# Expert feed-forward in units of 256 to 512 tokens, with stationary weights and routing in two groups

## The chip, the cores and the metric

One core of a Trainium2 chip runs the whole kernel in one launch. The metric is device time in microseconds (us), as the median of several executions. The page and the rows below come from one execution under the hardware profiler. The engines are PE (TensorE; PEld are its weight loads), DVE (VectorE), ACT (ScalarE), POOL (GpSimd) and SP (SyncE, which here only issues DMAs).

## The reference

2048 tokens of 512 numbers (4 sequences of 512) go through a masked cross-attention and then through a mixture of 8 experts, of which each token uses two.

```python
    x = x + _L0_xattn_ref(_layernorm(x, axis=-1), ctx_2048, mask_BxS2_bk0)
    x = x + _L0_ffn_ref(_layernorm(x, axis=-1), L0_ffn_router_weight, L0_ffn_w_in, L0_ffn_w_out, L0_ffn_bias)
    # attention: softmax over 512 memory tokens of q k / sqrt(512), masked, times the memory tokens
    # experts, x here the normalised rows:
        logits = (x @ router_weight.T).astype(jnp.float32)
        top_vals, top_idx = jax.lax.top_k(logits, TOP_K)          # 2 of 8
        top_gates = jax.nn.softmax(top_vals, axis=1).astype(x.dtype)
        def expert_step(acc, ew):
            wi, wo, g = ew                                        # wi (2048, 512), wo (512, 1024)
            h = x @ wi.T
            a, b = jnp.split(h, 2, axis=-1)
            o = jax.nn.silu(a) * b @ wo.T
            return (acc + g[:, None] * o, None)
```

The kernels compute only the two chosen experts of a token, so 4096 pairs of token and expert. With the reference's inputs the experts 0 to 7 get 557, 582, 342, 411, 801, 614, 495 and 294 tokens (the reference's own routing, evaluated on its inputs).

## The kernel before

Every large product is made in three passes of a rounded high part and a low part of both operands (`PASSES`: high x high, high x low, low x high). So each operand is split before use: ACT copies it into the rounded form (high), and DVE or POOL subtract that from the original (low).

**Attention.** Four batches of 4 tiles of 128 tokens; batch 0, a loop over 1 and 2, batch 3 written out. `slot(b, j)` on each engine is one tile. PE alternates `rows_turn` (4 transposes), `scores` (13 matmuls), `probs_turn` (4 transposes) and `read` (12 matmuls). In slot 3 of each batch PE also turns the second layer norm's rows of the batch before and makes the router's logits.

**Routing.** After the last logits, DVE alone picks the two best experts for all 16 tiles at once (`pick`), PE counts places with matmuls by a triangle of ones (L598 to L600), DVE builds one-hot tables (L1113 to L1122) and PE sums them (L606). The result is a list of tiles of 128 places, ordered by expert, and a plan with one entry for each tile. `keep_clock` on PE is idle work.

**Experts.** A loop over up to 39 tiles of which the live ones work. For a tile, `gather` (POOL, L412) fetches 128 rows by an indirect DMA, `x_turn` transposes them, `up(t, c)` (L626) makes 12 matmuls for each of 4 chunks with the *token rows stationary* and 512 columns of w_in moving. ACT and DVE make silu(a) * b, `g_turn` transposes it back (2 transposes a chunk), and `down(t, c)` (L644) makes 6 matmuls with the transposed product stationary and 512 columns of w_out moving. DVE scales by the gate (L1188), and POOL adds 128 rows into the output by an indirect accumulating DMA (L458), each after the landing of the last (`y_added`). When the next tile belongs to another expert, its weights, loaded by SP into `raw_in` and `raw_out` an expert ahead, are split chunk by chunk: ACT high parts, DVE the low part of w_in (L1162), POOL that of w_out (L396).

The order on each engine is as written in its block; semaphores alone tie the engines together. PE's order in a tile is:

```python
                up(t, 1)
                g_turn(t, 0)
                ...
                down(t, 2)
                g_turn(t, 3)
                up(t + 1, 0)
                down(t, 3)
```

Of the kernel before, what the change touches and what calls it, by code (L numbers as in the profile page):

```python
# [17 lines left out]
P = 128  # L18
F32 = mybir.dt.float32
# [16 lines left out]
def xattn_moe_kernel(nc, x, ctx_rows, ctx_cols, mask, router_cols, w_in, w_out, bias, out):  # L36
# [12 lines left out]
    SLOT_TILES = (TOP_K * T - E) // P + E  # L49
    SLOTS_T = SLOT_TILES + 2 + SLOT_TILES % 2  # L50
# [4 lines left out]
    xn_dram = nc.dram_tensor("xn_rows", (T, D), F32, kind="Internal").ap()  # L55

    with ExitStack() as ctx:
# [15 lines left out]
        rows = sb("rows", [P, 2, D])  # L73
        rowsT = [sb(f"rowsT{i}", [P, 2, KD, P], F32R) for i in range(2)]
        work = sb("work", [P, 2, D])
        probs = sb("probs", [P, 2, D])
        gT = [sb(f"gT{i}", [P, 2, KS, P], F32R) for i in range(2)]
# [12 lines left out]
        gates = sb("gates", [P, TOP_K, TT])  # L90
        marks = sb("marks", [P, 3, TOP_K, TT], F32R)
        spare_f = sb("spare_f", [P, SLOTS_T])
        gate_of = sb("gate_of", [P, SLOTS_T])
        token_of = sb("token_of", [P, SLOTS_T], I32)
        target_of = sb("target_of", [P, SLOTS_T], I32)
        idx, idx_to = sb("idx", [P, 1], I32), sb("idx_to", [P, 1], I32)
        plan = sb("plan", [1, 4, SLOTS_T], I32)
        nxt = sb("nxt", [1, SLOTS_T], I32)
        in_use = sb("in_use", [1, 1], I32)
        sink_act, sink_dve, sink_pool = (sb(f"sink_{e}", [P, 2 * CHUNKS]) for e in ("act", "dve", "pool"))  # L100

        gate_in, gate_out = sb("gate_in", [P, TT]), sb("gate_out", [P, TT])
        slots, slots_i = sb("slots", [P, TOP_K, TT]), sb("slots_i", [P, TOP_K, TT], I32)

        places, places_i = sb("places", [P, 2, TOP_K, TT]), sb("places_i", [P, 2, TOP_K, TT], I32)
        lane_ids = sb("lane_ids", [P, P])
        falling = sb("falling", [P, E])
        tile_starts = sb("tile_starts", [P, TT])
        token_ids = sb("token_ids", [P, TT])
        spare_row = sb("spare_row", [P, 1])  # L110
        not_first = sb("not_first", [P, E, TT])
# [3 lines left out]
        wout_flat = wout[:].rearrange("p h c w -> p (h c w)")  # L115
        CTXW = 2 * 2 * KD * M
# [11 lines left out]
        silus = [work[:, 0, i * CG:(i + 1) * CG] for i in range(2)]  # L128
        gated = [work[:, 1, i * CG:(i + 1) * CG] for i in range(2)]

        hot = wout_flat
        CT = TOP_K * TT
# [25 lines left out]
        b_scores = bank[2:4]  # L158
        b_rows2T = [bank[1], bank[5]]

        b_h = bank[0:4]
        b_gT = bank[4:6]
        b_xT, b_y = bank[6:8]

# [1089 lines left out]
```

## Time and profile before

| | |
|---|---|
| median of 3 executions | 861.13 us (861.1, 861.13, 863.52) |
| span of the profiled execution, first to last instruction | 860.2 us |
| around the span (median less span; the profiled execution's own time is not listed apart) | 0.9 us |
| first expert matmul | 201.60 us |
| last expert matmul ends | 847.0 us |
| PE busy | 802.8 us (93%) |
| DVE, ACT, POOL busy | 396.0, 318.6, 323.7 us |

The span falls into attention (0 to about 150 us), routing (about 150 to 201 us), experts (201 to 847 us) and an end of 13.2 us. A group of timeline rows starts at its first number and its second number is the time until the last of the group ends; matmuls of one group overlap in their records, so the pace of matmuls is read from the distance between the starts of groups.

### The profile page before, as it was taken

The page shows a single profiled execution, that of the slowest core. Times are in us where ns is not written, and L with a number is a line of the kernel's source. Part 1 is how long each engine was busy: PE and PEld are TensorE (multiplying, and loading weights), DVE is VectorE, ACT ScalarE, POOL GpSimd, SP SyncE. Part 2 cuts the span into 40 slices and gives each one's busy share as a digit, 9 for nine tenths or more (in the row PEclk, how much of TensorE's full clock was granted, in tenths as well). Part 3 has the DMA queues.
Part 4 walks back from the last instruction along what each step waited for, and adds up shares of the span by engine and source line. Part 5 has one row for each costly group of instructions (what it writes and reads, how often), then busy time and mean ns, then how long its engine had stood idle before and what let it go on. Part 6 is the DMA issues. An engine that isn't in the chain of part 4 may idle for free.

```text
span 860.2 us, 17726 instructions
## 1 busy us (share of the span) xinstructions
PE 802.8 (93%) x3892; PEld 659.5 (77%) x3893; DVE 396.0 (46%) x826; ACT 318.6 (37%) x780; POOL 323.7 (38%) x371
## 2 busy tenths in 40 slices
PE   5899999349999999999999999999999999999993
PEld 5778788248888888888888888888888888888882
DVE  4786774995222723263452272222362227226321
ACT  3555647203222622262352262222352226226321
POOL 4335253724112551246272254112173126414621
PEclk9999999759999999999999999999999999999997
DMA  8523453403611281119145128111136122811211
GB/s 279 182 90 131 156 214 123 171 0 106 250 24 24 72 286 32 24 24 329 24 178 176 26 85 279 24 24 28 33 134 219 24 32 92 267 24 24 36 25 24
DMA packets 28512, 92.48 MB, mean 108 GB/s; under 512 B 3344, under 2 KB 3344, under 8 KB 24400
## 3 DMA queue, kind: packets, MB, share of 16 engines
q1 hardware_dynamic: 19104, 68.44, 21.6%
q0 software_dynamic: 9392, 23.86, 13.1%
q8 instruction: 6, 0.10, 0.0%
q14 instruction: 10, 0.08, 0.0%
HBM read 262.95 MB, written 18.09 MB: 327 GB/s over the span
## 4 chain that ended last, share of the span: by engine, by line
PE 85%; DVE 6%; issue 2%; POOL 1%; ACT 0%; DVEq 0%; ACTq 0%; POOLq 0%
PE bank L626 46%; PE bank L644 23%; PE bank L484 7%; PE bank L526 4%; PE bank L509 3%; PE bank L541 1%; DVE work L1070 1%; POOL wout L422 1%; DVE bn L890 0%; DVE resid L964 0%; PE bank L606 0%; DVE bn L968 0%; DVE probs L1152 0%; DVE rows L925 0%; DVE wout L1113 0%
## 5 line engine op out<-in xcount | busy, mean ns | idle before, releaser
L626 PE MATMUL bank<-win,rowsT 128*128 128x512 f32 x1740 | 430.4, 397 | 0.9 <-DVE rowsT L1170 0.9
L626 PEld LDWEIGHTS bank<-win,rowsT 128*128 128x128 f32 x1740 | 318.5, 188 | 64.2 <-DVE rowsT L1170 1.1
L644 PE MATMUL bank<-wout,gT 128*128 128x512 f32 x864 | 222.4, 399 | 0.0
L1176 DVE TENSOR_TENSOR work<-bank,work 128x256 f32<-128x256 f32 x145 | 61.3, 423 | 282.4 <-ACT work L826 277.3
L644 PEld LDWEIGHTS bank<-wout,gT 128*128 128x128 f32 x864 | 154.1, 188 | 33.1 <-DVE gT L1180 6.0
L826 ACT ACTIVATE work<-bank 128x256 f32<-128x256 f32 x145 | 56.0, 386 | 321.1 <-PE bank L626 321.1
L407 POOL COPY sink_pool<-ones 128x1 f32<-128x1 f32 x119 | 21.9, 188 | 284.7 <-ACT sink_act L811 280.8
L396 POOL TENSOR_TENSOR wout<-raw_out,wout 128x1024 fp32r<-128x1024 f32 x30 | 94.0, 3150 | 33.3 <-ACT wout L756 28.4
L1180 DVE TENSOR_TENSOR gT<-bank,gT 128x256 fp32r<-128x256 f32 x144 | 60.0, 417 | 60.4 <-ACT gT L831 60.4
L1162 DVE TENSOR_TENSOR win<-raw_in,win 128x2048 fp32r<-128x2048 f32 x28 | 72.7, 2596 | 22.7 <-ACT win L756 22.7
L831 ACT ACTIVATE gT<-bank 128x256 fp32r<-128x256 f32 x144 | 54.9, 381 | 71.5 <-PE bank L484 71.5
L458 POOL DMA_INDIRECT out<-probs,idx_to x36 | 57.4, 1595 | 55.1 <-DVE probs L1188 48.8
L352 POOL TENSOR_TENSOR win<-raw_in,win 128x512 f32 (+1 forms) x30 | 39.3, 1336 | 62.6 <-ACT win L685 62.5
L756 ACT ACTIVATE win<-raw_in 128x2048 fp32r<-128x2048 f32 x32 | 61.3, 1916 | 3.0 <-issue 3.0
L484 PE MATMUL bank<-ident,work 128*128 128x128 f32 x288 | 54.7, 271 | 0.0
L484 PEld LDWEIGHTS bank<-ident,work 128*128 128x128 f32 x288 | 40.0, 139 | 18.8
L412 POOL DMA_INDIRECT rows<-xn_rows,idx x38 | 38.3, 1009 | 33.1 <-POOL idx L447 30.8
L526 PE MATMUL bank<-win,wout 128*128 128x512 f32 (+1 forms) x192 | 49.7, 409 | 0.1
L811 ACT COPY sink_act<-ones 128x1 f32<-128x1 f32 x239 | 38.8, 190 | 26.3 <-issue 23.6
L509 PE MATMUL bank<-win,rowsT 128*128 128x512 f32 (+1 forms) x192 | 47.6, 397 | 0.0
L484 PE MATMUL bank<-ident,rows 128*128 128x128 f32 x220 | 33.9, 277 | 9.7 <-DVE rows L925 4.6
L509 PEld LDWEIGHTS bank<-win,rowsT 128*128 128x128 f32 x192 | 36.9, 192 | 7.8
(149 smaller groups left out, 632.2 us busy)
## 6 DMA issues: line engine op xcount, KB each, us to landing
raw_in<-w_in SPq DMA_DIRECT2D x152, 1024.0 KB
raw_out<-w_out SPq DMA_DIRECT2D x152, 512.0 KB
raw_in<-ctx_cols SPq DMA_DIRECT2D x4, 1024.0 KB, 5.4
raw_in<-ctx_rows SPq DMA_DIRECT2D x4, 1024.0 KB, 6.3
out<-resid POOLq DMA_DIRECT2D x4, 1024.0 KB, 5.1
xn_rows<-raw_out SPq DMA_DIRECT2D x14, 256.0 KB, 2.1
resid<-x SPq DMA_DIRECT2D x1, 2048.0 KB, 11.5
resid<-x SPq DMA_DIRECT2D x2, 512.0 KB, 3.8
```

Of the source, the lines that this page charges most:

```text
L396: return pool.tensor_tensor(wout[:, LO, c, :], raw_out[:, c, :], wout[:, HI, c, :], ALU.subtract)
L458: pool.indirect_dma_start(out, bass.IndirectOffsetOnAxis(idx_to[:], 0), probs[:, 0, :], None, compute_op=ALU.add).then_inc(y_added, 16)
L484: mm = pe.transpose(dst[:, k * P:(k + 1) * P], src[:, k * P:(k + 1) * P], ident[:])
L509: mm = pe.matmul(b_scores[j % 2][:], rowsT[j % 2][:, s, k, :], ctx_part(par, 0, v, k), start=False, stop=(m == 3 * KD))
L526: mm = pe.matmul(b_read[:], probsT[j % 2][:, s, k, :], ctx_part(par, 1, v, k), start=(m == 0), stop=(m == 3 * KM - 1))
L626: mm = pe.matmul(b_h[c][:], rowsT[0][:, s, k, :], win[:, v, c, k * CF:(k + 1) * CF], start=(m == 0), stop=(m == 3 * KD - 1))
L644: mm = pe.matmul(b_y[:], gT[c % 2][:, s, k, :], wout[:, v, c, k * D:(k + 1) * D], start=(c == 0 and m == 0), stop=(c == CHUNKS - 1 and m = ...
L756: return act.activation(dst[:, HI, c, :], raw[:, c, :], ACT.Copy)
L826: act.activation(silus[c % 2], b_h[c][:, 0:CG], ACT.Silu).then_inc(silu_done, 1)
L1162: dve.tensor_tensor(win[:, LO, c, :], raw_in[:, c, :], win[:, HI, c, :], ALU.subtract).then_inc(win_ready[c], 1)
L1176: dve.tensor_tensor(gated[c % 2], b_h[c][:, CG:CF], silus[c % 2], ALU.mult).then_inc(g_done, 1)
L1180: dve.tensor_tensor(gT[c % 2][:, LO, :, :].rearrange("p k q -> p (k q)"), b_gT[c % 2][:, 0:CG], gT[c % 2][:, HI, :, :].rearrange("p k q -> ...
```

## The change

The experts' stage is written anew, the routing is cut in two, and buffers are laid over others to make room.

**Units.** Work is planned in units of one expert with 4 to 8 blocks of 64 places (256 to 512 tokens). The weights are now stationary (128 columns of w_in) and the transposed tokens move (256 to 512 columns). The product comes out already transposed, so `g_turn` is gone. `down` keeps the product stationary and 512 columns of w_out moving, per 128 tokens. PE has one copy of the body for each of the five sizes; the plan's word for a unit selects it. Four tiles of rows are always gathered and transposed, and four are always added to the output, the unused ones into spare rows.

```diff
+            def up(u, p, blocks, e):
+                c, s = divmod(p, KS)
+                pe.wait_ge(xT_ready, NP * u + NP)
...
+                cols = blocks * BLOCK
+                for half in range(2):
+                    m = 0
+                    for k in range(KD):
+                        at_f = k * CF + half * CG + s * P
+                        for v, w in PASSES:
+                            mm = pe.matmul(b_h[p % 2][half][:, 0:cols], win[:, w, c, at_f:at_f + P], xT[:, v, k, 0:cols],
+                                           start=(m == 0), stop=(m == 3 * KD - 1))
...
+            def down(u, p, blocks, e):
...
+                for j in range(tiles):
...
+                    lanes = min(P, blocks * BLOCK - j * P)
+                    for m, (v, w) in enumerate(PASSES):
+                        mm = pe.matmul(b_y[j][0:lanes, :], gT[p % 2][:, v, j * P:j * P + lanes], wout[:, w, c, s * D:(s + 1) * D],
+                                       start=(p == 0 and m == 0), stop=(p == FB - 1 and m == 2))
...
+            def last_part(u, blocks, e):
+                x_turn(u + 1, js=range(2))
+                down(u, FB - 2, blocks, e)
+                x_turn(u + 1, js=range(2, NP))
+                down(u, FB - 1, blocks, e)
+
+            def unit(u, blocks, e):
+                for p in range(FB):
+                    up(u, p, blocks, e)
+                    if 0 < p < FB - 1:
+                        down(u, p - 1, blocks, e)
+                last_part(u, blocks, e)
```

POOL's and DVE's parts of a unit (`turn`: the next unit has another expert, whose weights are split in this one, in pieces of 512 columns; experts follow each other from 0 to 7, all loaded):

```diff
+            def add_y(u, tiles):
+                for j in range(tiles):
+                    pool.wait_ge(y_added, 16 * (NP * u + NP - tiles + j))
+                    pool.sem_inc(order, 1)
+                    pool.wait_ge(y_copied, NP * u + NP - tiles + j + 1)
+                    pool.sem_inc(order, 1)
+                    pool.indirect_dma_start(out, bass.IndirectOffsetOnAxis(idx_to[:, j:j + 1], 0), y_rows[:, j, :], None,
+                                            compute_op=ALU.add).then_inc(y_added, 16)
...
+            def unit(u, e, turn):
+                gates_in(u, e)
+                for p in range(FB):
+                    product(u, p)
+                    g_lo(u, p)
+                    if turn and p >= KS:
+                        for i in range(2):
+                            win_lo(p // KS - 1, p % KS * 2 + i, e + 1)
+                x_lo(u + 1)
+                if turn:
+                    for i in range(4):
+                        win_lo(CHUNKS - 1, i, e + 1)
+                y_out(u)
```

**Routing in two groups.** The tokens of batches 0 and 1 are routed on DVE and PE within batch 3 of the attention. Unit 0, the lead, takes 256 tokens of expert 0 out of them, and its order is written out: between its parts DVE routes the second group and makes the plan of the other units.

```diff
+                if last and j == 0:
+                    route_pick(0)
+                if last and j == 1:
+                    route_slots(0)
+                    route_hot(0, 0)
+                if last and j == 2:
+                    route_hot(0, 1)
+                    route_gates(0)
...
+            first_win_lo(2, 1)
+            route_pick(1)
+            product(0, 2, NL)
+            g_lo(0, 2, NL)
+            route_slots(1)
+            product(0, 3, NL)
+            g_lo(0, 3, NL)
+            route_hot(1, 0)
+            route_hot(1, 1)
+            product(0, 4, NL)
+            g_lo(0, 4, NL)
+            route_gates(1)
+            route_tokens()
+            first_win_lo(3, 0)
...
+            plan_experts()
+            product(0, 6, NL)
+            g_lo(0, 6, NL)
+            plan_units()
+            product(0, 7, NL)
+            g_lo(0, 7, NL)
+            x_lo(1)
+            plan_sizes()
+            plan_words()
```

`plan_experts`, `plan_units`, `plan_sizes` and `plan_words` are 17, 11, 15 and 6 small dependent operations. The gates now travel as 8 more numbers of each stored row. By the plan's arithmetic the counts above give these units (expert: blocks): lead 4, 0: 5, 1: 4 and 6, 2: 6, 3: 7, 4: 8 and 5, 5: 4 and 6, 6: 8, 7: 5. Of 12 units three have 4 blocks, three 5, three 6, one 7 and two 8.

**Layer norm.** `1/sqrt` by ACT's Sqrt and DVE's reciprocal becomes Ln and Exp(-0.5 y) on ACT, of the same table as the softmax's Exp, with three DVE steps in place of five.

The order on PE, in the loop over tiles before: the body of one tile, from its first `up` to the loop's jump (the wait and register rows between are left out).

```order
L626 MATMUL bank<-win,rowsT 128x512 x12
L484 MATMUL bank<-ident,work 128x128 x2
L626 MATMUL bank<-win,rowsT 128x512 x12
L484 MATMUL bank<-ident,work 128x128 x2
L644 MATMUL bank<-wout,gT 128x512 x6
...
L484 MATMUL bank<-ident,rows 128x128 x4
...
L644 MATMUL bank<-wout,gT 128x512 x6
L670 UNCONDITIONAL_BRANCH
L668 REGISTER_ALU
L668 COMPARE_AND_BRANCH
```

And the last part of a unit of 4 blocks in the new loop, the fifth of the five bodies (L723 is `up`, L743 is `down`, L580 with resid the transposes of the next unit's rows).

```order
L723 MATMUL bank<-turned,win 128x256 x24
L704 ISA
L707 ISA
L580 MATMUL bank<-ident,resid 128x128 x8
L743 MATMUL bank<-wout,turned 128x512 x6
L707 REGISTER_ALU
L580 MATMUL bank<-ident,resid 128x128 x8
L743 MATMUL bank<-wout,turned 128x512 x6
L812 UNCONDITIONAL_BRANCH
L809 UNCONDITIONAL_BRANCH
L802 UNCONDITIONAL_BRANCH
L797 UNCONDITIONAL_BRANCH
```

Eight such groups of 24 make a body, and the loop's five bodies hold 304, 304, 280, 280 and 256 matmuls where the one before held 84. The 2-wide transposes of the product are gone.

On DVE, what stands in slot 2 of batch 3 between the step before and the next tile's row maximum; L1188 and L1191 are the one-hot tables, L1196 to L1205 the gates of the first group.

```order
L1128 BN_STATS bn<-resid 128x6
L1131 BN_AGGR mvs<-bn 128x2
L1188 TENSOR_TENSOR wout<-resid,lane_ids 128x1024
L1191 TENSOR_SCALAR wout<-lane_ids,resid,token_ids 128x128 x8
L1196 TENSOR_SCALAR resid<-gate_out 128x8
L1197 RECIPROCAL gates<-resid 128x8
L1198 TENSOR_TENSOR gates<-gates,gate_out 128x8
L1199 TENSOR_TENSOR resid<-resid,gates 128x64
L1200 TENSOR_TENSOR resid<-resid,gates 128x64
L1201 TENSOR_TENSOR resid<-resid 128x8x8
L1204 TENSOR_SCALAR taken<-taken 128x1
```

In the same place of the kernel before, from the scaling of the row to the next row's low part of the probabilities:

```order
L961 TENSOR_TENSOR smax<-smax,valid 128x1
L964 SCALAR_TENSOR_TENSOR resid<-bank,smax,resid 128x512
L968 BN_STATS bn<-resid 128x6
L971 BN_AGGR mvs<-bn 128x2
L947 TENSOR_REDUCE smax<-bank 128x1
L949 TENSOR_SCALAR smax<-smax 128x1
L953 TENSOR_TENSOR wout<-bank,wout 128x512
```

There the row maximum (L947, needed by the softmax) stood directly behind the step; the routing stood behind slot 3 and the tail of the attention. Now 18 operations stand ahead of it.

## Rows read from the trace of the kernel before

**Rows 1.** Busy time in stretches (last columns: granted clock, DMA share, GB/s).

```profile
107.00:141.00 34.00, 33.41 (x193) 28.36 (x190) 22.32 (x51) 18.77 (x33) 16.87 (x14) 1.00 0.47 187
149.00:201.00 52.00, 23.84 (x143) 22.27 (x141) 45.37 (x72) 12.73 (x18) 25.58 (x12) 0.64 0.22 76
201.00:847.00 646.00, 645.40 (x3036) 525.24 (x3036) 246.82 (x509) 223.20 (x618) 232.53 (x291) 1.00 0.33 97
184.00:188.00 4.00, 3.64 (x16) 3.49 (x16) 3.97 (x3) 0.00 (x0) 1.07 (x1) 0.50 0.00 0
```

**Rows 2.** PE's timeline within one tile (start us, length us, engine, line).

```profile
506.48 1.52 PE L644 MATMUL bank<-wout,gT 128*128 128x512 f32 x6
507.84 2.89 PE L626 MATMUL bank<-win,rowsT 128*128 128x512 f32 x12
510.56 0.38 PE L484 MATMUL bank<-ident,work 128*128 128x128 f32 x2
...
515.14 0.60 PE L484 MATMUL bank<-ident,rows 128*128 128x128 f32 x4
...
518.34 0.38 PE L484 MATMUL bank<-ident,work 128*128 128x128 f32 x2
```

**Rows 3.** PE's timeline: the narrowest matmuls at full clock, and narrow ones at half.

```profile
150.27 1.84 PE L541 MATMUL bank<-router,raw_out 128*128 128x8 f32 x16
184.08 3.64 PE L606 MATMUL bank<-wout 128*128 128x126 f32 x16 [9.37 <-POOL wout L422]
```

**Rows 4.** DVE, groups by shape: low parts, products, and small operations.

```profile
L1162 DVE TENSOR_TENSOR win<-raw_in,win 128x2048 fp32r<-128x2048 f32 x28 | 72.7, 2596 | 22.7 <-ACT win L756 22.7
L1176 DVE TENSOR_TENSOR work<-bank,work 128x256 f32<-128x256 f32 x145 | 61.3, 423 | 282.4 <-ACT work L826 277.3 <-issue 5.0
L1170 DVE TENSOR_TENSOR rowsT<-bank,rowsT 128x512 fp32r<-128x512 f32 x37 | 25.6, 692 | 0.6 <-ACT rowsT L821 0.3
```

**Rows 5.** Timeline of the routing on DVE and POOL.

```profile
140.65 0.17 DVE L900 TENSOR_SCALAR ve<-mvs 128x2 f32<-128x2 f32 x1
...
161.41 0.29 DVE L1073 TENSOR_TENSOR work<-falling,rows 128x128 f32<-128x128 f32 x1
...
162.26 8.95 POOL L392 TENSOR_TENSOR win<-raw_in,win 128x2048 fp32r<-128x2048 f32 x2
162.46 8.91 DVE L1070 TENSOR_TENSOR work<-work,rows 128x128 f32<-128x128 f32 x1
...
177.36 0.18 DVE L1104 CAST slots_i<-slots 128x32 int32<-128x32 f32 x1
177.58 0.18 DVE L1105 TENSOR_SCALAR places_i<-slots_i 128x32 int32<-128x32 int32 x1
...
178.11 2.29 DVE L1113 TENSOR_TENSOR wout<-places,lane_ids 128x2048 fp32r<-128x2048 f32 x1
```

**Rows 6.** Timeline at the end of the experts.

```profile
845.48 1.52 PE L644 MATMUL bank<-wout,gT 128*128 128x512 f32 x6
...
847.34 0.75 DVE L1188 TENSOR_SCALAR probs<-bank,gate_of 128x512 f32<-128x512 f32 x1 [0.74 <-PE bank L644]
...
848.94 1.59 POOL L458 DMA_INDIRECT out<-probs,idx_to  x1 [1.74 <-DVE probs L1188]
```

**Rows 7.** DMA issues: KB each, median us from issue to landing.

```profile
xn_rows<-raw_out SPq DMA_DIRECT2D x14, 256.0 KB, 2.1
...
rows<-xn_rows,idx POOLq DMA_INDIRECT x38, 3.4
out<-probs,idx_to POOLq DMA_INDIRECT x36, 4.9
```

**Rows 8.** The page: the DMA queue that loads PE's instructions (packets, MB, share).

```profile
q8 instruction: 6, 0.10, 0.0%
```

**Rows 9.** ACT and POOL, groups by shape.

```profile
L821 ACT ACTIVATE rowsT<-bank 128x512 fp32r<-128x512 f32 x37 | 22.4, 605 | 0.0
...
L352 POOL TENSOR_TENSOR win<-raw_in,win 128x512 f32 x16 | 20.3, 1293 | 38.2 <-ACT win L685 38.2
```

More of the change, by code:

```diff
@@ L72, in xattn_moe_kernel @@
         raw_out = sb("raw_out", [P, CHUNKS, WO])
[L73 to L77, printed above, removed]
+        turned = sb("turned", [P, 2 * KD * NQ + 2 * 2 * NQ], F32R)
         ident = sb("ident", [P, P])
@@ L668, in _ @@
-            with pe.Fori(0, SLOT_TILES) as t:
-                live = pe.snap(pe.value_load(plan[0:1, 3, bass.ds(t, 1)], min_val=0, max_val=1))
-                with pe.If(live != 0):
-                    tile(t)
+            up(0, 2, 4, 0)
+            down(0, 1, 4, 0)
+            rank(1)
+            up(0, 3, 4, 0)
+            down(0, 2, 4, 0)
+            up(0, 4, 4, 0)
+            down(0, 3, 4, 0)
+            table(1)
+            up(0, 5, 4, 0)
+            down(0, 4, 4, 0)
+            up(0, 6, 4, 0)
@@ L743, in slot @@
                 exps(n, j)
+                if last and j == 1:
+                    gate_exps(0)
                 if not first and j == 2:
@@ L868, in _ @@
-            for c in range(CHUNKS - 1):
-                split(1, c, 1, changed)
-            with act.Fori(0, SLOT_TILES) as t:
-                live = act.snap(act.value_load(plan[0:1, 3, bass.ds(t, 1)], min_val=0, max_val=1))
-                with act.If(live != 0):
-                    tile(t)
+            g_hi(0, 0, NL)
+            first_win_hi(2)
+            silu(0, 1, NL)
+            rows2_copy(B - 1, 2, tail=True)
+            rows2_copy(B - 1, 3, tail=True)
+            g_hi(0, 1, NL)
@@ new lines, in plan_words @@
+            def plan_words():
+                step(dve.scalar_tensor_tensor(out=word, in0=place, scalar=8.0, in1=expert, op0=ALU.mult, op1=ALU.add))
+                step(dve.tensor_scalar(size, size, 4.0, None, ALU.add))
+                step(dve.scalar_tensor_tensor(out=word, in0=word, scalar=8.0, in1=size, op0=ALU.mult, op1=ALU.add))
+                step(dve.scalar_tensor_tensor(out=word, in0=word, scalar=2.0, in1=is_turn, op0=ALU.mult, op1=ALU.add))
+                step(dve.scalar_tensor_tensor(out=plan[:], in0=word, scalar=2.0, in1=is_live, op0=ALU.mult, op1=ALU.add))
+                dve.tensor_copy(in_use[:], ends[:, E - 1:E]).then_inc(plan_ready, 1)
@@ new lines, in y_out, with col_of @@
+            def y_out(u, tiles=NP):
+                for j in range(tiles):
+                    dve.wait_ge(y_done, NP * u + NP - tiles + j + 1)
+                    if j == 0 and tiles == NP:
+                        dve.wait_ge(y_added, 16 * NP * u)
+                    dve.sem_inc(order, 1)
+                    at_u = col_of(NP * u + j)
+                    dve.tensor_scalar(y_rows[:, j, :], b_y[j][:], at_u, None, ALU.mult).then_inc(y_copied, 1)
+            def col_of(i):
+                return gate_of[:, i:i + 1] if isinstance(i, int) else gate_of[:, bass.ds(i, 1)]
```

1092 lines of the change are left out of this document (624 added, 468 removed).

## The prediction, made before the changed kernel ran

> **What bounds the kernel now.** I read the page's busy times first, then the stretches, then PE's timeline inside one tile, then the routing and the end. The page has PE busy 93% of the span. The stretch from 201 to 847 us shows PE busy 645.4 of 646.0 us at full clock, with DVE, ACT and POOL each under 40% [rows 1]: the 36 tiles are bound by PE and by nothing else. Between 149 and 201 us PE is busy 23.8 of 52 us, much of it idle work, while DVE is busy 45.4: the routing is a chain on DVE that nothing covers. Behind the last matmul come 13.2 us of scaling, one add of 4.9 us and the closing [rows 6, 7].
>
> A tile's price from starts of groups [rows 2]: 12 matmuls of 512 columns from 507.84 to 510.56, 0.227 each; `down`'s 6 from 506.48 to 507.84, 0.227 too. Four transposes and 12 matmuls take 3.20 us (515.14 to 518.34), so 0.12 a transpose. A tile is 72 x 0.227 + 12 x 0.12 = 17.8 us; 36 of them and one group of 12 give 643, against 646 seen.
>
> **PE's work in the new experts' stage.** 512 columns at 2.4 GHz (granted clock 1.00 in these stretches) are 0.213 us, so 0.014 us lie around each matmul. I price a matmul of N moving columns at N/2.4 GHz + 0.014: 0.121 (256), 0.147 (320), 0.174 (384), 0.201 (448) and 0.227 us (512). The trace has no 256-column matmul. From below: 16 records of 8 columns take 1.84 us, 0.115 each, whatever their width [rows 3]; that is the price of the weight load, and 0.121 lies just above it. From above: 0.227, that of 512 columns. Between them speaks the 126-column row at half clock (1.2 GHz, the 0.50 of rows 2): 3.64 us for 16, 0.228 each [rows 3], about twice 0.115. With a load behind the streaming it would be 0.105 + 0.23 = 0.335. Load and streaming overlap, the longer of them decides, and I take the formula.
>
> Ups are 192 per unit: 192 x (3 x 0.121 + 3 x 0.147 + 3 x 0.174 + 0.201 + 2 x 0.227) = 380.4 us, against 36 x 48 x 0.227 = 392.3 before. Downs stay at 36 tiles of 24, 196.1 us (a half tile still moves 512 columns). Transposes fall from 36 x 12 to 200 (8, then 16 for each of 12 gathers), 24 us for 52. PE's work is 600.5 us for 641: the change takes only 40 us off PE itself. The larger part must come from covering the routing.
>
> **Batch 3 of the attention.** DVE is busy 22.3 of 34 us in batch 3 [rows 1]. Into slots 0 to 2 go the first pick (14 operations of 64 numbers, 0.24 each by the 0.29 of 128 numbers [rows 5]: 3.4), slots (8 x 0.22: 1.8), one-hots (1024 numbers are half of 2.29 us; 8 of 128 at 0.25; twice: 6.3) and gates (8 x 0.2: 1.6), together 13.1 us, in line ahead of the row maximum and the rows' low parts that PE waits for. A slot is 6.6 us of PE and some 5 of DVE, so three slots hide about 5, and one tile of slack on PE some more. I take 6 us of delay, between 0 and 13. With 16 narrow matmuls for the table (1.8), DVE's L900 at 140.65 [rows 5] moves to 148.5.
>
> **The lead unit.** PE's share is 37.0 us (192 x 0.121 + 48 x 0.227 + 24 x 0.12), plus some 10 of the attention's rest and the router. DVE has in its queue, from 148.5 until the plan is ready: roots 2.6; last low part of the probabilities 0.7; 8 halves of w_in's low parts at 1.3 (half of 2.6 [rows 4]) 10.4; two residual tiles at 2.2 (three operations of 512 numbers at 0.69 and small ones), 4.4; six low parts of rows at 0.69, 4.1; 8 products and 8 low parts at 0.42, 6.7; pick 3.4, slots 1.8, one-hots 6.3, gates and tokens 2.2; 49 planner steps at 0.21 (the pitch from L1104 to L1105 [rows 5]) 10.3. That is 52.9 us, more than PE's 47, so DVE is the bound here. Waits: each low part waits for ACT's copy between (less than the 0.6 of 512 numbers [rows 9]: 8 x 0.5 = 4), PE's first up, logits and ranks 5. And POOL holds DVE: L1070 took 8.91 us for 0.29 while POOL's 8.95 ran [rows 5]. POOL has here 12 pieces of 1.3 us [rows 9], 16 us; I charge 4, between 0 and 16. So 66 us: the plan is ready at 214.5, 13 us later than the first expert matmul before, with 2 of the 36 tiles' worth done.
>
> **Units 1 to 11.** 600.5 - 37.0 = 563.5 us of PE. At a boundary, PE ends the last up, turns two tiles (1.0), down 6 (1.4 to 2.7), turns two (1.0), down 7, and then needs the low part of the fourth tile: ACT and DVE have it 1.3 us behind its transposes if not late. With down 7 at 1.4 (4 blocks) to 2.7 us that is 0 to 1 us short, more where ACT still splits weights. Then come the instructions. Before, 36 jumps back cost nothing (0.6 us idle in all [rows 1]), with a body of 84 matmuls. Now the bodies hold 256 to 304, five stand in a row, and each unit jumps over some of them and back past all.
>
> [...]
>
> By this trace I price one fetch at the 2.1 us of a plain DMA [rows 7], and 0 to 2 of them at a boundary, partly under down 7. I take 1.8 us a boundary for all of it: 20 us, between 3 and 60.
>
> POOL is not late: four adds in series are 4 x 5.05 = 20.2 us (4.9 to landing [rows 7] and a hand-over), the gather behind them 8 more, in a smallest unit of 36 us; a turn delays them by some 4. Within a unit one part (an up and a down) lasts PE 4.2 us or more; ACT has five operations at 0.6 for it at most [rows 9], DVE four at 0.69 [rows 4].
>
> **The end.** The last unit adds four tiles one behind another, the fourth into spare rows. From the last matmul: 1.1 us until the first scaled tile is there (its 0.75, behind the low parts of a dead next unit), 20.2 for the adds, and 6.4 as from the landing (848.94 + 4.9) to 860.2 before. 27.7 us for 13.2: I take 28.
>
> **Small edits.** Ln and Exp in place of Sqrt drop ten table loads on ACT, at 0 (ACT's slack in the attention hides them), between -3 and 0. The 8 gate columns are nothing beside 512. [...]
>
> **The sum.** 214.5 + 563.5 + 20 + 28 = 826 us of span for 860.2; with the 0.9 around it 827, against the median 861.1.
>
> [...]
>
> **The rivals.**
>
> (a) *Each boundary costs a full refill.* For it: no row shows a jump to code not held. Against: only 0 to 2 fetches, and down 7 covers 1.4 to 2.7 us. Two fetches of 2.1 and some 2 of loading and deciding the word, less a cover of 1.2, are 5 us at 11 boundaries: 55 for 20, so 862, about the same as before. [...]
>
> (b) *Stationary weights lay the load bare.* Every up costs 0.2 us or more whatever its width, as a load of 0.115 that begins only when the stream is through (0.107 + 0.115 at 256). All 2304 ups then cost some 0.227: 523 us for 380, so 970 us. The change is slower than before from a mean of 0.181 on in place of 0.165 (the 37 us of gain over 2304 matmuls are 0.016). Against it stands the 126-column row; for it, that all fast rows of before have 512 columns to hide in. This is the slower side.
>
> (c) *The lead is quick.* POOL and ACT cost nothing and batch 3 hides its routing: 214.5 - 15, and boundaries of 0.7: 827 - 15 - 12 = 800.
>
> (d) *The lead is slow.* POOL holds DVE for its whole 16 us and batch 3 pays all 13: 827 + 19 = 846.
>
> (e) *It doesn't do what it says.* With other counts the units change: one more tile costs 5.4 us of down and up to 5 of up. The 36 adds of before [rows 7] match the counts, so this is nearly excluded.
>
> **Chances.** Forecast 0.55 (its own range 810 to 840), (c) 0.15, (d) 0.13, (a) 0.11, (b) 0.05, else 0.01. The range 796 to 859 leaves out 0.07 at (b) and the upper half of (a) and some 0.08 below (c). About 0.3% (2.6 us) is what a measurement of this kernel can tell from no change. Half of (a) falls on the slower side or within: faster 0.88, same 0.03, slower 0.09.
>
> **What would show it.** Up groups of 24 at 256 columns every 2.9 us and at 512 every 5.4; above 4.8 at 256 it is (b). The first group of unit 1 near 215 us, with the planner's last operation on DVE just ahead of it; 202 or less is (c), 230 or more (d). Idle time on PE between the last down of a unit and the next up of 1 to 3 us, put down to DVE's last low part or to nothing; 5 or more is (a). Four adds spaced 5 us at the end, last matmul near 798. The prediction is wrong if PE idles inside units, where I have none, or if batch 3 ends more than 13 us late.

## The result: 1008.5 us for a forecast of 827

| | before | after |
|---|---|---|
| device time, median | 861.1 us | 1008.5 us (1005.7 to 1010.7) |
| profiled span | 860.2 us | 1007.2 us |
| instruction fetches (q8) | 6 | 100 |

The ratio is 1.170, 95% interval 1.167 to 1.174. The change is slower, by 147 us; the prediction had said 827 us, range 796 to 859. These are the lines of the page of the changed kernel that answer to those read before: totals by engine, the 40 slices (25 us each), the instruction queue, the chain by engine, and the two costly groups of matmuls (L723 is the first product, L743 the second).

```profile
PE 781.1 (78%) x4172; PEld 690.2 (69%) x4173; DVE 422.1 (42%) x809; ACT 311.9 (31%) x568; POOL 288.9 (29%) x282
...
PE   6999989865936859559589769989187596998970
...
PEclk9999888997977969879889979999689798998995
...
q8 instruction: 100, 1.64, 0.8%
...
PE 64%; issue 19%; DVE 9%; DMA 2%; ACT 2%; DVEq 0%; POOL 0%; ACTq 0%; POOLq 0%; SPq 0%
...
L723 PE MATMUL bank<-turned,win 128*128 128x256 f32 (+4 forms) x2304 | 417.2, 340 | 167.0 <-issue 167.0
...
L743 PE MATMUL bank<-wout,turned 128*128 128x512 f32 (+1 forms) x864 | 216.7, 395 | 1.2 <-ACT raw_out L875 0.9
```

PE was one solid row of nines in the experts before (its row of that page, slices of 21.5 us):

```profile
PE   5899999349999999999999999999999999999993
```

Now its row is broken at most changes of unit, and the clock's row with it. The instruction queue had 6 packets before [rows 8] and has 100. The loss has one name: 167.0 us of idle time ahead of L723, all put down to "issue", which is time in which the engine waited for nothing that the profile shows. The waits of the changed kernel (us in total, times, longest) say how often:

```profile
PE bank L723 <- issue: 167.0, 11, 24.9
```

Eleven waits, one ahead of each of the units 1 to 11, from 3.4 to 24.9 us long. PE's timeline around one of them, and the stretches of the gap itself and behind it (columns as in [rows 1]):

```profile
282.62 1.04 PE L580 MATMUL bank<-ident,resid 128*128 128x128 f32 x8
283.42 2.31 PE L743 MATMUL bank<-wout,turned 128*128 128x512 f32 x9
310.21 7.41 PE L723 MATMUL bank<-turned,win 128*128 128x256 f32 x48 [24.48 <-issue]
```

```profile
285.70:310.20 24.50, 0.02 (x1) 0.00 (x0) 6.07 (x10) 2.84 (x6) 9.37 (x9) 0.58 0.57 154
310.20:323.00 12.80, 12.79 (x84) 12.31 (x85) 3.46 (x5) 3.13 (x6) 6.40 (x9) 0.87 0.48 107
323.00:340.00 17.00, 17.00 (x122) 15.98 (x121) 5.53 (x8) 4.88 (x9) 0.00 (x0) 1.00 0.01 3
```

For 24.5 us no engine has much to do (DVE 6.1, ACT 2.8, POOL 9.4). The granted clock is 1.00 in the first 3.8 us of the gap and 0.50 from 289.5 us on (the window's mean is 0.58), and it stays at 0.50 until 313.4, 3.2 us into the next unit; from there it is 1.00. The matmuls of 256 columns start 0.213 us apart in this run at 0.50, for 0.120 at 1.00, so part of the gap is paid twice. Behind the eleven gaps the clock stays at 0.50 for 3.1 to 6.0 us. PE's branches are not among its matmuls but in its sequencer's records, which began the first branch 1.4 to 3.6 us before the last matmul ended at the boundaries of units 2 to 11. What the sequencer did stands in these records, which the views leave out because branches are not busy time:

```
branch records of PE's sequencer at a boundary, ns; "exit" is the jump out of a body, "way back" the loop's
        PE idle   begun before the last matmul ended   begun in the gap
unit 2  24.5 us   exit L810 3375                       way back L795 5587, tests L800 5753, L803 4791, L810 5007
unit 3  16.0 us   way back L795 3303                   tests L800 4155, L803 78, L804 4247
unit 4  22.2 us   exit L803 3339                       way back L795 5284, tests L800 6123, L803 78, L804 4627
unit 6  15.6 us   exit L804 4117                       exit L803 4533, way back L795 7516, test L800 66
unit 7   3.9 us   exit L800 185, way back L795 226,    none
                  tests L800 208, L803 3692
```

The test for a live unit (L797, 75 ns) is left out. The short records, 66 to 235 ns in this run, are called branches to code at hand here; the long ones took 3.3 to 7.5 us, 32 of them by the start of unit 11, 4.6 in the mean. What a long one waits for stands in the records of the instruction queue (q8): within each long record start one or two of its packets (the fetches of this text), 16 KB each and 0.9 to 2.2 us long, and within none of the short ones. The q8 line for the time of unit 2's way back alone (286.3 to 292.0 us), and for its whole gap:

```profile
q8 instruction: 2, 0.03, 4.5%
```

```profile
q8 instruction: 8, 0.13, 3.5%
```

So the jumps fetch code. A boundary has up to five such jumps. The one that begins while the last matmuls still run is hidden in whole or in part, and one to four fall on an empty engine, except at units 7 and 11, where the single long one is cut short by the matmuls too.

**Where the 181 us over the forecast are.** The first unit of the plan starts at 236.7 instead of 214.5 (+22, of which the version without jumps below keeps 10.4). The eleven units take 738.0 us instead of the 583.5 forecast with their boundaries (+154.5). The end takes 32.5 instead of 28 (+4.5). Together 181; 826 + 181 is the span of 1007.

### The profile page after: what moved, and what is told of

It reads as the page before. It is cut to its first block, busy times and chain, and to the rows that moved or that the text cites. A ratio compares the mean times of both kernels' runs of the same rounds, so it can differ in the third digit from the quotient of the medians.

```text
span 1007.2 us, 14141 instructions
## 1 busy us (share of the span) xinstructions
PE 781.1 (78%) x4172; PEld 690.2 (69%) x4173; DVE 422.1 (42%) x809; ACT 311.9 (31%) x568; POOL 288.9 (29%) x282
## 4 chain that ended last, share of the span: by engine, by line
PE 64%; issue 19%; DVE 9%; DMA 2%; ACT 2%; DVEq 0%; POOL 0%; ACTq 0%; POOLq 0%; SPq 0%
PE bank L723 39%; PE bank L743 16%; PE bank L622 3%; PE bank L580 2%; PE bank L605 2%; DVE turned L1367 2%; DMA out<-resid,idx_to 1%; PE bank L637 1%; DVE resid L1383 1%; PE bank L686 1%; DVE resid L1124 1%; DVE bn L1128 0%; DVE wout L1191 0%; DVE bn L1052 0%; DVE turned L1191 0%
## 5 line engine op out<-in xcount | busy, mean ns | idle before, releaser
L723 PE MATMUL bank<-turned,win 128*128 128x256 f32 (+4 forms) x2304 | 417.2, 340 | 167.0 <-issue 167.0
L723 PEld LDWEIGHTS bank<-turned,win 128*128 128x128 f32 x2304 | 387.1, 200 | 196.6 <-issue 171.9
L1383 DVE TENSOR_TENSOR resid<-bank,resid 128x512 f32<-128x512 f32 (+1 forms) x96 | 64.2, 669 | 426.3 <-PE bank L723 424.4
L743 PE MATMUL bank<-wout,turned 128*128 128x512 f32 (+1 forms) x864 | 216.7, 395 | 1.2 <-ACT raw_out L875 0.9
L743 PEld LDWEIGHTS bank<-wout,turned 128*128 128x128 f32 (+1 forms) x864 | 153.2, 182 | 34.7 <-ACT raw_out L875 1.3
L475 POOL TENSOR_TENSOR wout<-raw_out,wout 128x512 fp32r<-128x512 f32 x64 | 87.8, 1383 | 267.9 <-ACT wout L977 245.1
L499 POOL DMA_INDIRECT out<-resid,idx_to x46 | 72.4, 1574 | 304.9 <-DMA out<-resid,idx_to 146.1
L1387 DVE TENSOR_TENSOR turned<-resid,turned 128x512 fp32r<-128x512 f32 (+1 forms) x96 | 64.6, 673 | 71.6 <-ACT turned L960 71.6
L1361 DVE TENSOR_TENSOR win<-raw_in,win 128x512 fp32r<-128x512 f32 x112 | 71.7, 688 | 0.0
L967 ACT ACTIVATE win<-raw_in 128x512 fp32r<-128x512 f32 x112 | 63.1, 622 | 0.0
```

The costliest lines, as they stand in the source:

```text
L475: pool.tensor_tensor(wout[:, LO, c, half], raw_out[:, c, half], wout[:, HI, c, half], ALU.subtract).then_inc(wout_ready[c], 1)
L499: pool.indirect_dma_start(out, bass.IndirectOffsetOnAxis(idx_to[:, j:j + 1], 0), y_rows[:, j, :], None, compute_op=ALU.add).then_inc(y_add ...
L723: mm = pe.matmul(b_h[p % 2][half][:, 0:cols], win[:, w, c, at_f:at_f + P], xT[:, v, k, 0:cols], start=(m == 0), stop=(m == 3 * KD - 1))
L743: mm = pe.matmul(b_y[j][0:lanes, :], gT[p % 2][:, v, j * P:j * P + lanes], wout[:, w, c, s * D:(s + 1) * D], start=(p == 0 and m == 0), st ...
L967: act.activation(win[:, HI, c, of], raw_in[:, c, of], ACT.Copy).then_inc(win_hi[c], 1)
L1361: dve.tensor_tensor(win[:, LO, c, of], raw_in[:, c, of], win[:, HI, c, of], ALU.subtract).then_inc(win_ready[c], 1)
```

## Experiments

All were timed beside the kernel before (861.5 to 861.7 us there). Wherever an edit is "PE's loop", the other engines are as in the changed kernel.

**1. No jumps at all.** PE's eleven units are written out in the order of this input's plan; nothing is read or tested. It fits this routing alone.

```diff
-            with pe.Fori(1, UNITS) as u:
-                now = unit_word(pe, u)
-                ...
+            for u, (e, blocks) in enumerate(((0, 5), (1, 4), (1, 6), (2, 6), (3, 7), (4, 8), (4, 5), (5, 4), (5, 6), (6, 8), (7, 5)), 1):
+                unit(u, blocks, e)
```

> The units' order stands written out on PE for this input's routing (eleven units in a row, no loop, no word of the plan read on PE); all else as in the changed kernel. It is right for this input alone. Theory A, jumps of PE to code that is not held cost 3 to 8 us each: the 11 idle stretches before units (169 us) shrink to 1 us or less each and the half-clock stretches behind them (about 20 us) go with them: 1008 - 169 - 20 + 5 = 824 us. Rival B, the volume of code (some 600 instructions a unit must be loaded, jumps or not): gaps of 10 us and more stay, 950 to 1000 us. Rival C, data (gathered rows, DVE's low parts, the adds) come late: gaps stay as they are, 1005 us.

Measured 839.3 us, ratio 0.975 (0.973 to 0.978). The same matmuls, in the same order, on the same data, and 169 us less. Rivals B (the volume of code) and C (late data) are out, as their gaps of 10 us and more are gone. It is 15 us over the 824 of theory A. The page and the waits of this kernel:

```profile
PE 761.7 (91%) x4172; PEld 672.1 (80%) x4172; DVE 429.1 (51%) x809; ACT 311.6 (37%) x568; POOL 292.0 (35%) x282
...
PE   5899988988699899999999999999899999999940
...
q8 instruction: 33, 0.54, 0.3%
```

```profile
PE bank L743 <- DVE turned L1367: 4.7, 3, 2.2
PE bank L723 <- DVE in_use L1326: 4.3, 1, 4.3
PE bank L723 <- DVE turned L1347: 3.6, 7, 0.6
```

No wait for "issue" is left at L723. 33 fetches of 16 KB stand in the long straight program, one every 14 to 31 us between 228 and 795 us, each 0.9 to 1.4 us long, and no idle time of PE is put down to "issue" at a product. Seven of the boundaries still cost 0.4 to 0.6 us, waiting for the low part of the fourth tile. These small waits on data, which the jumps had covered, are a large part of the 15 us: 7.9 ahead of L723 (4.3 of it for the plan) and 5.5 ahead of L743, where 5 in all was expected.

**2. One body, always 8 blocks.** Loop and word stay, all tests of the size go.

```diff
-                    with pe.If(bit_2 != 0):
-                        unit(u, 8, e)
-                    with pe.Else():
-                        ...
+                    unit(u, 8, e)
```

> One body of 8 blocks for every unit in the loop on PE (up always moves 512 columns), word, live test and jump back remain, the size is not looked at. PE's work per unit is then 192 x 0.227 + 96 x 0.227 + 1.9 = 67.3 us, 740 for eleven. Theory A: the body (304 matmuls) stays held, gaps are 1 us or less: 220 + 740 + 5 + 32 = 997 us, with fetches of PE's queue near 10. Rival B (volume loaded for every unit): gaps of 8 to 15 us, 1090 to 1160. Rival D, reading and testing the word itself costs: two tests and a load at 5 us, gaps of 10 us, 1107 us.

Measured 1000.5 us, ratio 1.163 (1.159 to 1.168). A unit takes 67.1 us, the next follows with no gap, and there are 10 fetches. This clears the loop, the word's load and the way back over a body of 304 matmuls: once the body has run, the gaps are 0.0 us. Theory A's 997 us is met.

**3. Two bodies, 8 and 6 blocks.**

```diff
+                    with pe.If(pe.snap(bit_2 | (bit_0 & bit_1)) != 0):
+                        unit(u, 8, e)
+                    with pe.Else():
+                        unit(u, 6, e)
```

> Two bodies, 8 blocks (for sizes 7 and 8) and 6 (for 4, 5, 6), 584 matmuls in the loop. PE's work: 3 x 67.3 + 8 x 51.7 = 615 us. Theory A: both are held, gaps about 1 us: 220 + 615 + 8 + 32 = 875 us. Rival B (volume): gaps of 8 to 15, 960 to 1030. Rival D (cost of each test): three tests, gaps of 10 to 15, 1000.

Measured 896.5 us, ratio 1.040 (1.037 to 1.043). 584 matmuls of code are held: 16 fetches, and after each body has run once the gaps are 0.1 to 1.0 us. I expected 875. The first unit starts at 230.8 where I had 220, after a wait of 11.2 us in which the plan also becomes ready, and the first entry into the body of 8 costs 3.9; the units behind these two waits run 2.8 and 1.6 us longer than others of their width, the first with the granted clock at 0.50 for its first 6.1 us, the second from 0.5 to 3.9 us behind its start.

**4. Three bodies, 8, 6 and 4 blocks** (one more `If` inside the `Else`, with `unit(u, 4, e)`).

> Three bodies, 8, 6 and 4 blocks, 840 matmuls in the loop, some 1730 instructions. PE's work: 3 x 67.3 + 6 x 51.7 + 2 x 36 = 584 us. Theory A with all three held: 220 + 584 + 10 + 32 = 846 us. If what is held is less than these three (the place where the loop outgrows it lies between two and five bodies): gaps of 4 to 10 us on some boundaries, 880 to 930. Rival B: 950 and more.

Measured 877.7 us, ratio 1.019 (1.016 to 1.022). 840 matmuls are nearly held: 31 fetches; eight of ten boundaries cost up to 1.8 us, the two entries into the body of 4 cost 4.5 and 9.7. The time is above the 846 for three held bodies and just under the 880 to 930 for bodies partly held. In the sequencer's records just five branches after unit 1's start are long, 3.6 to 5.5 us, two of them behind the last unit. The waits of the one, two and three bodies show the price come back:

```profile
PE bank L723 <- issue: 6.7, 1, 6.7
```

```profile
PE bank L723 <- issue: 15.4, 4, 11.2
```

```profile
PE bank L723 <- issue: 29.5, 7, 11.0
```

**5. Distance, or code run lately?** All five bodies stand in the program, but the first test is one that every live unit passes.

```diff
-                    with pe.If(bit_2 != 0):
+                    with pe.If(pe.snap(now & 1) != 0):
                         unit(u, 8, e)
```

> All five bodies of TensorE's loop stand in the program as in the changed kernel, but the first test is one that every live unit passes, so only the body of 8 blocks runs; the rest is skipped by the same jumps. Work done: as with one body alone (1000.5 us, no gaps). Theory A1 (what costs is a jump to code that was not run lately; code that is never run takes no room): gaps of 0 to 1 us, 1000 us. Theory A2 (what costs is the distance: body 8's exit jumps over four bodies, the way back over all five, and both land outside a held stretch): two or three jumps of 3.3 to 7.5 us at each of ten boundaries, 1070 to 1150 us.

Measured 1005.2 us, ratio 1.164 (1.160 to 1.168). From unit 3 on the gaps are 0.0. Ahead of unit 2 stand 3.1 us, when the exit over the four bodies is taken for the first time: a record of 4.0 us with one fetch, and the only long one of the run. Its q8 line and a boundary:

```profile
q8 instruction: 12, 0.20, 0.1%
```

```profile
499.89 2.99 PE L743 MATMUL bank<-wout,turned 128*128 128x512 f32 x12
502.72 3.57 PE L723 MATMUL bank<-turned,win 128*128 128x512 f32 x15
```

So it is not how far a jump goes (this one leaps over four bodies and back), nor how much code the program has, but whether its target was run recently enough to be held. The rival of distance (theory A2) falls.

**6. The choice moved into the slices, without and with a hint.** One walk through the program per unit, short jumps over the widths not taken, one far jump back. Both leave out the second product of the fourth tile for the one unit of 7 blocks, 24 matmuls or 5.4 us, which the text of the expectation does not say.

```diff
+                    for p in range(FB):
+                        up_of(u, p, tests, e)
+                        if 0 < p < FB - 1:
+                            down_of(u, p - 1, tests, e)
-            with pe.Fori(1, UNITS) as u:
+            with nc.Fori(1, UNITS, engines=[mybir.EngineType.PE], hint_back_edge=True) as u:   # the second kernel alone
```

> The choice by size is moved from the whole unit into each of its eight slices: the five variants of a slice's 24 matmuls stand one after the other, then those of the second product for 2, 3 and 4 tiles, then the next slice. So a unit walks forward through the program, with short jumps over the variants not taken (at most 96 matmuls), and only the loop's way back is a far jump. It is right for any routing. Theory A: 839 us of the written-out order plus ten to eleven far jumps of about 4.7 us, 885 to 900 us. Rival (code in order is not brought in fast enough either: a slice of 4.6 us now passes about 147 matmuls' worth of code): gaps inside every unit, above 950 us.

> As the one by slices, with the loop's way back announced to the engine at the loop's head, so that its target can be brought in ahead. If the price of a far jump is the wait for its code, and the announcement brings it in: gaps fall from about 5 us to under 1 us, 840 to 850 us, below the kernel before (861). If the announcement does nothing (or is lost by the time of the jump): as without it, 885 to 900 us.

Measured 957.8 us (ratio 1.108, 1.103 to 1.113) and 924.9 us (1.072, 1.069 to 1.075). Both are above what I expected. Waits for "issue" ahead of the first product (L827 here), without the hint and with it:

```profile
PE bank L827 <- issue: 102.2, 28, 10.0
```

```profile
PE bank L827 <- issue: 67.7, 25, 8.4
```

Two findings. First, a boundary has more than the far jump: 2.2 us behind the end of the way back comes a second long record, a branch at L800 of 1.0 to 2.7 us that ends 1.3 to 1.4 us behind the end of a fetch, in eight of eleven turns (with the hint in six, of 1.1 to 2.2 us), and the eleven boundaries take 88 of the 102.2 us, 8 each where I had 4.7. Walking forward past code that is not run needs 150 and 139 fetches, and costs 17 and 14 short waits inside units, 14 us of each sum, and 7 and 9 us more ahead of the second product. That was my rival's claim; it is true in kind, at 21 to 23 us, and smaller than the boundaries. Second, the hint works, in part. What it adds is one record of PE's sequencer at the loop's head in every turn (BRANCH_PREFETCH_HINT, L854, 35 to 55 ns). The record of the way back (L854) is 3.5 to 6.2 us over eleven turns without it (mean 5.1) and 1.5 to 2.6 with it (mean 1.9). Without it a fetch begins within that record in all eleven turns, with it in two; in the other nine the last fetch began 0.5 to 0.9 us ahead of the record. The whole run has 139 fetches for 150, one less a turn. Which code a fetch brings is not in the records. The same boundary, without and with:

```profile
473.80 4.47 PE L827 MATMUL bank<-turned,win 128*128 128x448 f32 x11 [10.05 <-issue]
```

```profile
462.67 3.71 PE L827 MATMUL bank<-turned,win 128*128 128x448 f32 x9 [5.24 <-issue]
```

A single jump through a table to the five bodies, for which I expected 940 to 990 us, has no result, so its price is not shown.

**7. Code made small enough: three widths in each slice.** Units of 4 and 5 blocks run 5, of 7 and 8 run 8; the third and fourth tile of the second product are short optional pieces. 703 matmuls of code, written for any routing; this input's routing alone was run.

```diff
+                with pe.If(sizes["8"] != 0):
+                    work(8)
+                with pe.Else():
+                    with pe.If(sizes["6"] != 0):
+                        work(6)
+                    with pe.Else():
+                        work(5)
...
+                    for j, test in ((3, "four"), (2, "three")):
+                        with pe.If(sizes[test] != 0):
+                            tile(j)
+                    tile(0)
+                    tile(1).then_inc(y_part, 1)
```

> A version for any routing. The choice by size stands in each slice, as in the two by slices, but with three widths (units of 4 and 5 blocks run 5, of 6 run 6, of 7 and 8 run 8) and the second product's third and fourth tile as short optional pieces. That is some 700 matmuls of code instead of about 1190 by slices and 1430 in five bodies; two bodies (584) stayed held, three (840) nearly. Theory A: if all of it stays held, boundaries cost under 1 us: 839.3 plus 5 us for each of the three units that run a wider width (less the 2.5 us wait in the units of 4) plus a few us of tests, 848 to 858 us, below the kernel before. If 700 matmuls are not held, 4 to 10 us return at each boundary: 880 to 920 us.

Measured 867.0 us, ratio 1.008 (1.005 to 1.011). All of it stays held; the q8 line, the waits (L809 is the first product) and a boundary:

```profile
q8 instruction: 13, 0.21, 0.1%
```

```profile
PE bank L809 <- issue: 26.1, 11, 8.5
```

```profile
373.11 2.33 PE L834 MATMUL bank<-wout,turned 128*128 128x512 f32 x9
377.62 3.58 PE L809 MATMUL bank<-turned,win 128*128 128x384 f32 x19 [2.18 <-issue]
```

No branch record is above 0.4 us. Less the first entry of 8.5, in which the plan also becomes ready (4.3 in the written-out order), ten boundaries cost 17.6 us, 1.8 each. With no long branch left, that is put down to the word, its bits and the tests in a row on an empty PE, though no run takes it apart. It misses my 848 to 858 by these and by the first entry, and is 0.8% above the kernel before. So 141 us of the changed kernel's time are won back without fixing the routing, but no version written for any routing beat the kernel before.

**8. The end.** On the version of 7, and on the written-out order, the add of a tile without tokens becomes a plain write of one row.

```diff
+                with pool.If(real != 0):
+                    pool.indirect_dma_start(out, bass.IndirectOffsetOnAxis(idx_to[:, j:j + 1], 0), y_rows[:, j, :], None,
+                                            compute_op=ALU.add).then_inc(y_added, 16)
+                with pool.Else():
+                    pool.dma_start(out[T:T + 1, :], y_rows[0:1, j, :]).then_inc(y_added, 16)
```

> The version by slices with three widths, and besides the adds of tiles that hold no token are replaced by a plain write of one row to the spare row. At the end of the kernel three adds and one short write stand where four adds stood, each add 5.8 us after the one before: 2 to 5 us less than the same without it. If the last unit's adds are not what ends the kernel: no difference.

> The written-out order of TensorE's eleven units (839.3 us) with the adds of tiles that hold no token replaced by a plain write of one row. By the end's chain of adds, 5.8 us apart: 834 to 837 us. If the adds before the last unit's also held something up, more.

Measured 867.1 us (ratio 1.007, 1.004 to 1.010) and 837.8 us (0.972, 0.969 to 0.975). Against 867.0 and 839.3 that is nothing, and 1.5 us with intervals that overlap. The fourth add is no more than a small part of the end, and I can't say that it is any; inconclusive. POOL's timeline of the written-out order with its four adds, and with the write (L511) as the fourth:

```profile
816.77 1.56 POOL L499 DMA_INDIRECT out<-resid,idx_to  x1 [4.17 <-DMA out<-resid,idx_to]
822.50 1.56 POOL L499 DMA_INDIRECT out<-resid,idx_to  x1 [4.17 <-DMA out<-resid,idx_to]
```

```profile
817.78 1.55 POOL L508 DMA_INDIRECT out<-resid,idx_to  x1 [4.37 <-issue]
823.60 0.58 POOL L511 DMA_DIRECT2D out<-resid  x1 [4.27 <-DMA out<-resid,idx_to]
```

The step before it still has its 5.7 and 5.8 us, and each span ends 13 to 14 us after the last issue, whichever it is.

**9. The lead without GpSimd's pieces.** On the written-out order, the eight subtractions for expert 0's output weights are left out in the lead, so that it works with low halves of zero.

> The written-out order (839.3 us), and GpSimd leaves out the eight subtractions that split expert 0's output weights in the lead stretch (eight pieces of 1.28 us between 162 and 213 us); it only signals them. The low halves are zero instead. If GpSimd's pieces hold VectorE up and make the lead late (theory L1): the first unit of the plan starts 3 to 8 us earlier, 831 to 836 us. If VectorE's own chain of steps decides (L2): under 1 us of change, 838 to 840 us.

Measured 832.5 us, ratio 0.966 (0.963 to 0.969), 6.8 less than the written-out order, with intervals apart. The first unit of the plan starts at 218.8 instead of 224.95. One low part on DVE that fell beside POOL's pieces, in the written-out order, and the same operation here:

```profile
210.12 2.95 DVE L1367 TENSOR_TENSOR turned<-resid,turned 128x256 fp32r<-128x256 f32 x1 [0.48 <-ACT turned L940]
```

```profile
207.74 0.43 DVE L1372 TENSOR_TENSOR turned<-resid,turned 128x256 fp32r<-128x256 f32 x1 [0.48 <-ACT turned L945]
```

2.95 us for 0.43: POOL's two pieces from 210.2 to 212.8 stand beside it. The page's busy times of this kernel, to compare with those of the written-out order above:

```profile
PE 761.1 (92%) x4172; PEld 671.8 (81%) x4172; DVE 422.1 (51%) x809; ACT 311.9 (38%) x568; POOL 286.4 (34%) x278
```

DVE's same 809 operations take 422.1 us for 429.1, and the first unit starts 6.1 earlier. L1, that POOL decides the lead's lateness together with DVE's queue, stands.

## Why the prediction was wrong, by its own steps

- **The price of a boundary: this is the step that failed.** "I price one fetch at the 2.1 us of a plain DMA, and 0 to 2 of them at a boundary, partly under down 7", 20 us in all, between 3 and 60. PE waited 167.0 us ahead of the eleven units. Three terms of the forecast price were mis-sized. A jump to code that is not held took 3.3 to 7.5 us, 4.6 in the mean: a transfer of the code itself took 0.9 to 2.2, near the 2.1, but there were often two, up to 3.4 us went by before the first, and 1.2 to 2.2 behind the end of the last. There were 32 such jumps over eleven boundaries with 51 fetches in them, 4.6 a boundary for the 0 to 2: out of the body, back, and the tests of the size. The cover was there and too small: in the gap shown above the exit jump began at 282.4 and ended at 285.8, as the last matmul did (285.7), so one of five was hidden and four fell on an empty engine.
- **What the jumps cost in all.** The spans of the changed kernel and of the written-out order are 170.7 us apart. The first unit of the plan starts 11.8 us later. The eleven units take 158.9 us longer: PE is idle in them for 150.7 against 9.2 us, and busy for 587.2 against 569.9, 17.3 longer, with the granted clock at 0.50 for 3.1 to 6.0 us behind each gap (0.89 in the mean from 236 to 980 us, for 0.99 in the written-out order's 224.9 to 804). The ends are alike.
- **The bound was made from one row.** The 2.1 us was a DMA of data; no row of before showed a jump to code not held, as its whole run had 6 fetches [rows 8] and its loop of 84 matmuls turned with 0.6 us of idle time in all [rows 1]. So the 0 to 2 fetches at a boundary were an estimate that no row showed. The kernel before had no way to show the price, and 60 us was therefore no bound from above. What was known was the number of jumps in the code, up to five per boundary, 55 in all: at 2.1 us each that is 115 us at most, and so above the range that was given.
- **Rival (a) had the right mechanism.** The changed kernel has 100 fetches, with one or two inside each long branch record and none inside the short ones, so PE waits at such a branch while a DMA runs. The rival had 5 us a boundary where 15 was measured; it had 0.11.
- **PE's pace** held. Starts of the first product's matmuls in the changed kernel lie 0.120, 0.147, 0.174, 0.202 and 0.227 us apart at full clock, for 0.121, 0.147, 0.174, 0.201 and 0.227 forecast, and at a granted clock of 0.50 0.213 for 256 columns and 0.267 for 320. So 256 columns more cost 0.107 us at 1.00, 2.4 columns a ns, and 64 more cost 0.054 at 0.50, 1.2 a ns: that is what the runs show of the prediction's 2.4 and 1.2 GHz, which no row of before gave. Rival (b), the load laid bare, is out. One reading of this step needs a correction: the clock of 0.50 stands in rows 1, not 2.
- **Batch 3 and the lead** were under-sized. DVE's first root operation behind batch 3 came at 154.8 in the written-out order, for 148.5 (delay 12 where I took 6, inside its 0 to 13). The plan was ready at 224.6 for 214.5, so some 4 us more came in the lead itself. The charge for POOL was 4; taking eight of its pieces away gave 6 to 7.
- **Units without jumps** were forecast at 583.5 with boundaries; the written-out order has 579.1 (224.9 to 804.0). "PE idles inside units, where I have none" was wrong for the two units of 4 blocks: 2.2 us each, ahead of the first part of the second product. At the start of unit 2, DVE makes four low parts of w_in (2.5 us) and scales four full tiles (2.7) before the first product, while PE's two first parts last only 6.0.
- **The layer norm's edit.** ACT has 4 table loads of 1.28 us in the changed kernel, one at 1 us and the next at 169, where the kernel before had 13, ten of them at the Sqrt and the Exp of the attention: Ln and Exp cause none between them.
- **The end** was forecast at 28 and is 32.5: the four issues 5.8 apart instead of 5.05, and 14.0 instead of 11.3 us from the last issue to the end.
- By these, the forecast of the span for a program without jumps was 10.5 us short (826 + 10.4 - 4.4 + 4.5 = 836.5, the span of experiment 1). That part of the forecast came near by terms that partly cancel. In device time it was 12 short: the profiled execution took 838.6 us, 2.1 around its span where the sum had 0.9, and the median is 839.3.

The chances were wrong too: every case in which the kernel is slower was thought to be (b) or the upper half of (a), put at 0.09 (0.05 and half of 0.11 are 0.105), when the one cost without a row in the trace was also the one with the most occasions.

## What to carry to other kernels

Count the code that a loop really runs, turn by turn, against what is known to be held: here a loop of up to 703 matmuls of TensorE's code turned with no fetch once each part had run, and one of 840 and above paid again; a variant per size multiplies it. Where a jump to code not held can't be ruled out, multiply the jumps by some 5 us (4.6 in the mean here, and 5.1 for the far way back), less the one that the last matmuls cover, and add the clock behind the gap (0.50 for 3.1 to 6.0 us here). Variants that share their common part (957.8 us, and 867.0 with three widths), or besides a hint for the way back (924.9, the way back 1.9 us for 5.1), cost less than whole bodies side by side (1008.5), and the written-out program had 33 fetches and no wait for "issue" ahead of a product.

## What the runs showed of the hardware that was not expected

- A jump to code not held takes PE's sequencer 3.3 to 7.5 us, with one or two fetches of 16 KB in it that take 0.9 to 2.2 us each; the 2.1 us of a data transfer [rows 7] are under half of the mean of 4.6. Whether the loads of weights that run beside it (DMA busy 0.57 in the gap shown) make it longer is not shown.
- The sequencer came to the jumps 1.4 to 3.6 us before the last matmul ended, so that the first long one was hidden in whole or in part.
- What is held goes by what was run, not by distance: with four bodies never run between body and way back there were 12 fetches and gaps of 0.0 us.
- 703 matmuls of loop code are held (13 fetches), 840 not quite (31). With 1424 in five bodies (100 fetches) the way back was at hand only from the body of 8 blocks, which stands first (0.23 us behind units 6 and 10).
- Code in order came in unseen where all of it is run (33 fetches in the written-out order, no wait for "issue" ahead of a product), but with short waits when most of it is jumped over (150 fetches, 17 waits inside units ahead of the first product).
- A hint at the loop's head takes a far jump back from a mean of 5.1 to 1.9 us; behind it comes a second long branch record of 1.1 to 2.2 us in six of eleven turns.
- GpSimd's elementwise pieces stretch a VectorE operation from 0.43 to 2.95 us, as one did in the kernel before [rows 5]; what is new is its weight, 6 to 7 us of the lead for eight pieces.

Open is where exactly between 703 and 840 matmuls the limit lies and how what is held is chosen, and why the last of the adds takes 14.0 us to the end.
